# Input gates of two LSTM steps in one product, moved by DMA and ScalarE

**Profile.** The page is one execution under the profiler, slowest core; times in us unless marked ns, Lnnn a source line. Parts: engine busy times, 40 slices in busy tenths (PEclk is TensorE's granted clock), DMA queues, the critical chain, the costliest instruction groups (busy, mean ns, idle before and its releaser), DMA issues.

```text
span 1194.9 us, 76185 instructions
## 1 busy us (share of the span) xinstructions
PE 1132.1 (95%) x34490; PEld 787.2 (66%) x34490; DVE 684.5 (57%) x3223; ACT 474.5 (40%) x1677; POOL 239.8 (20%) x584
## 2 busy tenths in 40 slices
PE   4999999999999999999999999999999999979998
PEld 2677677776677677767777667667667767744443
DVE  4455555555555555555555555555555555549998
ACT  1333333333333333333333333333333333329887
POOL 1011111111111111111111111111111111119997
PEclk9999999999999999999999999999999999989999
DMA  5000000000000000000000000000000000001222
GB/s 227 5 14 13 13 12 13 13 14 13 11 14 13 11 13 13 13 14 12 13 13 13 11 14 13 10 14 13 14 10 14 13 13 12 9 22 45 74 77 73
DMA packets 25459, 28.15 MB, mean 24 GB/s; under 512 B 3248, under 2 KB 20016, under 8 KB 24624
## 3 DMA queue, kind: packets, MB, share of 16 engines
q1 hardware_dynamic: 24416, 21.84, 5.7%
q10 hardware_dynamic: 720, 1.44, 0.3%
HBM read 19.08 MB, written 4.19 MB: 19 GB/s over the span
## 4 chain that ended last, share of the span: by engine, by line
PE 84%; DVE 6%; ACT 4%; issue 3%; DMA 2%; POOL 0%; SPq 0%; POOLq 0%; DVEq 0%
PE bank L753 23%; PE bank L778 19%; PE bank L879 9%; PE bank L733 9%; PE bank L771 8%; PE bank L722 5%; PE bank L725 4%; ACT tg L409 4%; DVE masked L528 3%; DVE aw L541 2%; PE bank L793 1%; PE bank L786 1%; DMA xa<-in_x_tbd 1%; PE bank L761 1%; PE bank L742 1%
## 5 line engine op out<-in xcount | busy, mean ns | idle before, releaser
L778 PE MATMUL bank<-vals,aw 128*8 128x128 f32 (+3 forms) x8192 | 296.6, 273 | 1.5 <-issue 1.3
L753 PE MATMUL bank<-keys,hT 128*8 128x154 f32 (+3 forms) x8192 | 290.8, 293 | 0.2 <-DVE hT L548 0.2
L753 PEld LDWEIGHTS bank<-keys,hT 128*8 128x8 f32 (+3 forms) x8192 | 200.9, 88 | 60.6 <-DVE hT L548 0.7
L778 PEld LDWEIGHTS bank<-vals,aw 128*8 128x8 f32 (+3 forms) x8192 | 201.9, 89 | 5.1 <-issue 3.0
L404 ACT ACTIVATE expo<-masked,neg_max 128x154 f32<-128x154 f32 x256 | 108.7, 425 | 201.7 <-DVE neg_max L528 201.7
L418 ACT ACTIVATE ctx_attn<-bank,bo 128x32 f32<-128x32 f32 x256 | 73.5, 287 | 272.0 <-PE bank L786 263.8
L557 DVE TENSOR_SCALAR vs<-bank,rden 128x128 f32<-128x128 f32 x256 | 89.8, 351 | 111.1 <-PE bank L778 94.6
L541 DVE TENSOR_TENSOR aw<-bank,cst 128x64 f32<-128x64 f32 x256 | 57.5, 224 | 132.0 <-PE bank L764 131.7
L528 DVE CUSTOM_DVE_ANT_0 masked<-bank,cst 128x154 f32<-128x154 f32 x256 | 81.7, 319 | 75.2 <-PE bank L753 69.2
L326 POOL TENSOR_SCALAR ve<-mv 128x1 f32<-128x1 f32 x64 | 14.2, 222 | 515.4 <-DVE mv L471 515.4
L733 PE MATMUL bank<-wg,ctx_attn 128*32 128x128 f32 x2032 | 112.5, 284 | 3.6 <-issue 1.5
(11 more groups left out here) (101 smaller groups left out, 1616.7 us busy)
## 6 DMA issues: line engine op xcount, KB each, us to landing
ctx_attn<-in_ctx_dup SPq DMA_DIRECT2D x4, 1024.0 KB, 12.8
xb<-in_x_tbd SPq DMA_DIRECT2D x64, 64.0 KB, 1.8
xo<-in_x_tbd SPq DMA_DIRECT2D x16, 256.0 KB, 2.7
out<-res SPq DMA_DIRECT2D x16, 256.0 KB, 2.0
xa<-in_x_tbd SPq DMA_DIRECT2D x63, 64.0 KB, 1.8
wf<-in_w_gates ACTq DMA_DIRECT2D x1, 832.0 KB, 12.2
ew<-in_expert_w SPq DMA_DIRECT2D x1, 512.0 KB, 15.4
bi<-in_b_ih ACTq DMA_DIRECT2D x1, 256.0 KB, 3.8
```

What stands on the lines that cost most here:

```text
L753: last = mm(ps_row[g][rows_of(j, width), :], pair_of(hT[g], j * NP + i, i), keys[:, g * J * NP + j * NP + i, :], start=(i == NP - 1), stop ...
L778: last = mm(ps_val[g][rows_of(j, width), :], pair_of(aw[g], j * NP + i, i), vals[:, g * J * NP + j * NP + i, :], start=False, stop=(i == 0 ...
```

**Old kernel.**

| quantity | value |
|---|---|
| time, median of 2 runs | 1199.99 us (1197.94 to 1202.03) |
| profiled execution, own time | 1196.69 us |
| profiled execution, span | 1194.9 us |
| PE (TensorE matmul) busy | 1132.1 us, 95%, 34490 instructions |
| DVE (VectorE) busy | 684.5 us, 57% |
| ACT (ScalarE) busy | 474.5 us, 40% |
| POOL (GpSimd) busy | 239.8 us, 20% |
| chain of waits, by engine | PE 84%, DVE 6%, ACT 4%, issue 3%, DMA 2% |
| granted TensorE clock, mean | 0.996 |

**Reference program.**

```python
def step(carry, x_t):
    h, c, attn = carry
    inp = jnp.concatenate([x_t, attn], axis=-1)
    gates = inp @ W_ih.T + b_ih + h @ W_hh.T + b_hh
    i, f, g, o = jnp.split(gates, 4, axis=-1)
    c = sigmoid(f) * c + sigmoid(i) * tanh(g)
    h = sigmoid(o) * tanh(c)
    q = h @ Wq.T                                   # attend(h)
    alpha = softmax(einsum('bc,bsc->bs', q, context))
    ctx = einsum('bs,bsc->bc', alpha, context)
    attn = tanh(concatenate([ctx, h], axis=-1) @ Wout.T + b_out)
    return (h, c, attn), attn
# x: (64, 128, 128); xs = layernorm(x) over time; all widths are 128
x = x + scan(step, zeros, layernorm(x))
x = x + experts(layernorm(x))     # top 2 of 8, gates from the mean over time, gelu
```

**Modification.** The x part of the gates, with the bias, is computed for two steps (128 rows: two steps by 64 sequences) in two products of 256 columns whose stationary operand is xT. The result lies in bank 7 with the 128 rows on partitions; ScalarE copies it to SBUF, sixteen DMA transfers spread it into the layout of the gates, and for each step and half ScalarE copies it into the gates' bank, where the h and attention products are added. The layer norm of x runs further ahead, the attention accumulator moves to banks 2 and 3, the transposes of y and z to banks 5 and 4, and the product of hT with wh for half 0 stands between two groups of value products.

```diff
-        ps_atT = [bank[g][:, 128:128 + NB] for g in range(G)]
+        ps_atT = [bank[2 + g][:, 384:384 + NB] for g in range(G)]
...
-        ps_y = bank[7][:, 0:128]
-        ps_zT = bank[7][:, 128:256]
+        ps_zT = bank[4][:, 128:256]
+        ps_y = bank[5][:, 128:256]
+        ps_xg = bank[7][:, :]
...
+            def spread(n):                                   # SyncE
+                sp.wait_ge(s_xe, n + 1)
+                if n >= 2:
+                    for g in range(G):
+                        sp.wait_ge(s_in[g], 2 * n - 2)
+                for ug in range(U * G):
+                    for q in range(J):
+                        sp.dma_start(x_gates[n % 2][32 * q:32 * q + 32, ug, :],
+                                     x_rows[32 * ug:32 * ug + 32, 128 * q:128 * q + 128]).then_inc(s_xg[n % 2], 16)
...
+            def copy_x_rows(n):                              # ScalarE
+                act.wait_ge(s_xp, n + 1)
+                if n >= 1:
+                    act.wait_ge(s_xg[(n - 1) % 2], SPREAD * ((n - 1) // 2 + 1))
+                act.copy(x_rows[:, :], ps_xg).then_inc(s_xe, 1)
...
+            def place_x_gates(t, g):
+                if t % U == 0:
+                    act.wait_ge(s_xg[t // U % 2], SPREAD * (t // U // 2 + 1))
+                if t >= 1:
+                    act.wait_ge(s_tg, 2 * t - 1 + g)
+                act.copy(ps_gates[g], x_gates[t // U % 2][:, t % U * G + g, :]).then_inc(s_in[g], 1)
...
             for t in range(T):                               # ScalarE, the scan
+                n = t // 2
                 gates_tanh(2 * t, 0)
                 if t >= 1:
                     attn(2 * t - 1, t - 1, 1)
                 c_tanh(2 * t, 0)
+                if t + 1 < T:
+                    place_x_gates(t + 1, 0)
                 gates_tanh(2 * t + 1, 1)
                 c_tanh(2 * t + 1, 1)
-                if t % 2 == 0 and t // 2 + 1 < STEPS2:
-                    copy_xT(t // 2 + 1)
-                if t % 2 == 1 and t >= 5:
-                    store_z(t // 2 - 2)
+                if t + 1 < T:
+                    place_x_gates(t + 1, 1)
+                if t % 2 == 0 and n >= 2:
+                    store_z(n - 2)
                 exps(2 * t, 0)
                 exps(2 * t + 1, 1)
+                if n + 2 < STEPS2:
+                    if t % 2 == 0:
+                        copy_xT(n + 2)
+                    else:
+                        copy_x_rows(n + 2)
                 attn(2 * t, t, 0)
...
                 row_max(2 * t, 0)                            # VectorE, the scan
-                if t % 2 == 0:
-                    if n >= 1:
-                        ln2_add(n - 1)
-                    if n + 2 < STEPS2:
-                        ln1_stats(n + 2)
-                        ln1_mean_var(n + 2)
-                else:
-                    if n >= 1:
-                        ln2_apply(n - 1)
-                    if n + 2 < STEPS2:
-                        ln1_apply(n + 2)
+                if t % 2 == 0 and n >= 1:
+                    ln2_add(n - 1)
+                if t % 2 == 0 and n + 3 < STEPS2:
+                    ln1_apply(n + 3)
+                if t % 2 == 1 and n + 4 < STEPS2:
+                    ln1_stats(n + 4)
+                    ln1_mean_var(n + 4)
                 row_max(2 * t + 1, 1)
...
                 scale_values(2 * t, 0)
                 if t % 2 == 0 and n >= 1:
                     ln2_stats(n - 1)
                     ln2_mean_var(n - 1)
+                if t % 2 == 1 and n >= 1:
+                    ln2_apply(n - 1)
                 scale_values(2 * t + 1, 1)
...
+            def x_gate_rows(n, half):                        # TensorE
+                if half == 0:
+                    pe.wait_ge(s_xc, n + 1)
+                    if n >= 1:
+                        pe.wait_ge(s_xe, n)
+                to, part = ps_xg[:, 256 * half:256 * half + 256], slice(2 * half, 2 * half + 2)
+                mm(to, ones[:, :], b3[:, part, :, :].rearrange("p q m h -> p (q m h)"), start=True, stop=False,
+                   skip_group_check=True)
+                last = mm(to, xT[n % 2][:, :], wg[:, 0, part, :, :].rearrange("p q m h -> p (q m h)"),
+                          start=False, stop=True, skip_group_check=True)
+                if half == 1:
+                    last.then_inc(s_xp, 1)
...
-            def x_gates(t, g):                               # four bias and four x products
+            def open_gates(g):                               # once, ahead of the scan
+                mm(ps_gates[g], ident, ident, start=True, stop=True, skip_group_check=True).then_inc(s_go, 1)
...
-            def h_uses(g, is_last):
+            def h_gates(t, g):
+                pe.wait_ge(s_in[g], t + 1)
                 for q in range(J):
+                    mm(ps_gates[g][quadrant(q), :], hT[g][:, PAD:], wg[:, 2, q, :, :], start=False, stop=False,
+                       skip_group_check=True)
+
+            def h_out(g):
+                for q in range(J):
+                    mm(ps_atT[g][quadrant(q), :], wh[:, quadrant(q)], hT[g][:, PAD:], start=True, stop=False,
                        skip_group_check=True)
...
             for t in range(T):                               # TensorE, the scan
                 if t >= 1:
                     attn_gates(ka, t, 0)
-                    h_uses(1, False)
+                    h_gates(t, 1)
+                    h_out(1)
                     transpose_attn(kb - 2, 1)
-                if t + 1 < T:
-                    pe.wait_ge(s_tg, ka + 1)
-                    x_gates(t + 1, 0)
+                if t % 2 == 0 and n + 2 < STEPS2:
+                    transpose_x(n + 2)
+                if t % 2 == 0 and n >= 2:
+                    transpose_z(n - 2)
+                if t % 2 == 1 and n + 2 < STEPS2:
+                    x_gate_rows(n + 2, 0)
                 if t >= 1:
                     attn_gates(kb, t, 1)
-                if t % 2 == 0 and t // 2 + 1 < STEPS2:
-                    transpose_x(t // 2 + 1)
-                if t % 2 == 0 and t >= 2:
-                    transpose_y(t // 2 - 1, t // 2 - 2)
-                if t % 2 == 1 and t >= 5:
-                    transpose_z(t // 2 - 2, t // 2)
-                if t + 1 < T:
-                    pe.wait_ge(s_tg, kb + 1)
-                    x_gates(t + 1, 1)
+                if t % 2 == 0 and n >= 1:
+                    transpose_y(n - 1)
+                if t % 2 == 1 and n + 2 < STEPS2:
+                    x_gate_rows(n + 2, 1)
                 scores(ka, 0)
                 scores(kb, 1)
                 transpose_exp(ka, 0)
-                h_uses(0, t == T - 1)
+                if t + 1 < T:
+                    h_gates(t + 1, 0)
                 tail_values(ka, 0)
-                values(0, (3, 2))
+                values(0, (3,))
+                h_out(0)
+                values(0, (2,))
                 transpose_exp(kb, 1)
```

More of the change, by code:

```diff
@@ L38 @@
 FV = FG - 1
+SPREAD = 16 * U * G * J
 C_ID = 0
@@ L48 @@
 C_ONE = C_BIG + PC
-C_ALL = C_ONE + NB
+C_ALL = C_ONE + 128
 SLOT = (1, 2, 3, 0)
@@ L77, in constants @@
             c[32 * j + 1 - half:32 * j + R:2, C_BIG + col] = BIG
-    c[[0, 32, 64], C_ONE:C_ONE + NB] = 1
+    c[[0, 32, 64], C_ONE:C_ONE + 128] = 1
     return c
@@ L122, in xattn_moe @@
         b3 = sb("b3", [128, J, 4, 32], BF16)
-        ones = sb("ones", [128, NB], BF16)
+        ones = sb("ones", [128, 128], BF16)
         onesf = sb("onesf", [B, 128], F32)
@@ L159, in xattn_moe @@
         xT = [sb(f"xT{n}", [128, U * B], F32) for n in range(2)]
+        x_rows = sb("x_rows", [128, J * 128], F32)
+        x_gates = [sb(f"x_gates{n}", [128, U * G, 128], F32) for n in range(2)]
         y = sb("y", [128, D], F32)
@@ L232, in xattn_moe @@
         s_xc = sem("ln1_copied")
+        s_xp = sem("x_gates_summed")
+        s_xe = sem("x_gates_copied")
+        s_xg = [sem(f"x_gates_spread{n}") for n in range(2)]
+        s_in = [sem(f"x_gates_placed{g}") for g in range(G)]
+        s_go = sem("gate_banks_opened")
         s_xb = sem("xb_loaded")
@@ L288, in load_xa @@
                 sp.dma_start(xa[:, :], x_tb[n * 128:(n + 1) * 128, :]).then_inc(s_xa, 16)
+            def spread(n):
[7 more added lines that the diff above has]
+                                     x_rows[32 * ug:32 * ug + 32, 128 * q:128 * q + 128]).then_inc(s_xg[n % 2], 16)
             load_xa(1)
             load_xa(2)
+            spread(0)
+            load_xa(3)
+            spread(1)
             for n in range(STEPS2):
-                if n >= 1:
[L294 to L297, removed]
+                if n + 4 < STEPS2:
+                    load_xa(n + 4)
+                if n + 2 < STEPS2:
+                    spread(n + 2)
+                if n + 1 < STEPS2:
+                    sp.wait_ge(s_y, n + 1)
+                    sp.dma_start(xb[:, :], x_tb[(n + 1) * 128:(n + 2) * 128, :]).then_inc(s_xb, 16)
             def load_x(tile):
@@ L334, in rstd2, with add_z @@
```

(131 more changed lines are left out.)

**Effect.** Slower: a run takes 13.6% more time than it did.

The kernel became slower: 1362.26 us (median of 11 runs, 1356.26 to 1372.24) against 1201.51 us, a ratio of 1.1357 with a 95% interval of 1.1322 to 1.1392.

A forecast was written before the change was run, and what follows sets the result against it. A loop of dependent operations between TensorE, ScalarE and VectorE was taken as the bound; 0.12 + 0.05 + 0.06 - 0.15, nearly 0.1 us per step, gave 10 us in 128 steps, plus a few ahead of the scan: 1211 us, range 1190 to 1230.

The forecast's parts named there:

- The transfers have about 4 us to spare: Sixteen transfers per two steps, spreading the x product into the gates' layout: claimed to have about 4 us to spare.
- Slower by over 2%: Outcome for the whole kernel: slower than before by over 2%, chance 0.23; within 2% had 0.67.
- The loop between the engines as the bound, and little gained from TensorE: In the scan, dependent operations between TensorE, ScalarE and VectorE bound a step; removing products gains about 0.15 us per step.
- The copy between the c tanh and the gate tanh, 0.12 us late: ScalarE's copy for half 0, at 0.28 us, ends 0.12 us after the gate tanh of half 1 had started.
- The hT product among the value products, 0.06 us: The hT product of half 0, moved from a wait for aw to among the value products, costs 0.06 us.
- The half product, 0.1 us late on odd steps: The 256-column half product, estimated at 0.5 us, delays half 1's attention product about 0.1 us on odd steps, 0.05 per step.
- The sum, +0.1 us per step: Terms per scan step, 0.12 + 0.05 + 0.06 - 0.15: nearly 0.1 us slower, 10 us in 128 steps.

**Why the prediction was wrong.**

The main cause of the slowdown is the serial issue of sixteen transfers on SyncE for every two steps: 14.4 us from the first issue to the last landing in the turn followed here, 11.6 of them issuing, in a circle that runs from the copy to x_rows through the placing of the x gates, the gate tanh and the scores back to the next copy to x_rows. The circle took 18.86 us where two steps had taken 15.96, and ScalarE waited 2.65 us per pair of steps for a landing, 164 us in 62 pairs against 160.8 us measured. That the two sums agree so closely is partly chance, for with this wait alone taken away only 86 us came back (the second user of the queue, below). With four transfers of 64 KB in place of sixteen of 16 KB (same bytes, the rows not spread) the kernel took 1187.2 us, where the kernel before took 1201.0; with eight of the sixteen issued by GpSimd it took 1203.7 us, where the kernel before took 1194.6.

- **"The transfers have about 4 us to spare": this step failed.** The path was seen, but the time of the transfers on it was mis-sized. The prediction doesn't show its working; rows give it. In the run with four transfers, the placing copy that needs the result starts 11.1 us after the first issue (607.56 to 618.63 us): that is the room. An x load issued by itself had taken 0.33 us on SyncE in the kernel before, and 1.8 us from issue to landing, so sixteen of that kind would land 6.8 us after the first issue and leave about 4 us. Issued one behind the other, each took 0.59 us at the median and 0.73 us on average with the gaps and the longer ones (up to 1.9 us), and the last landed 3.4 us after its own issue began (1.8 to 3.8 us in other turns). That is 14.4 us, 7.6 more than 6.8 and 3.3 beyond the room; ScalarE waited 3.12 us in that turn. The Trainium skill, "DMA: Bandwidth & Descriptors", section "Issuing engines are not separate DMA queues", calls the issuing time usually small relative to the transfer itself and the only thing that several issuing engines save. The second half agrees with the run that shared the issue with GpSimd; the first half doesn't hold here, where a transfer took 0.73 us to issue and a median of 2.2 us from issue to landing, and issuing sixteen in a row made 11.6 of the 14.4 us. Slower by over 2% had a chance of 0.23 in the prediction, but no case in it tied that to the transfers.
- **What was not seen: a second user of the queue.** The x rows of the layer norm come through the same queue, behind the sixteen. With nobody in the scan waiting for the sixteen, the kernel still took 1276.2 us, with 1.6 us per wait for those rows; with that one load moved to GpSimd's queue it took 1193.3 us. It shows in the kernel after already: in its next turn, from 618.45 us on, the chain closes through this load (632.06 us, below) and not through the placing copy.
- **The loop between the engines as the bound, and little gained from TensorE: right.** Without the transfers after the first two pairs of steps, everything else kept, the kernel took 1193.0 us, 0.7% under the kernel before, although TensorE was freed of the 0.46 us twice per step.
- **The copy between the c tanh and the gate tanh, 0.12 us late: too large.** With four transfers the copy took 0.26 us and started 0.1 us before the c tanh had ended; the gate tanh started 0.06 us after the attention product had ended, as in the kernel before (0.07 us).
- **The hT product among the value products, 0.06 us: right.** In the same run the value product behind it starts 0.06 us after it.
- **The half product, 0.1 us late on odd steps: somewhat too small.** In that run the attention product of half 1 starts 0.25 us after attention is ready on the odd step, and 0.05 us after it on the even step.
- **The sum, +0.1 us per step: the wrong sign, small.** With four transfers the scan took 1005.0 us against 1013.6, 0.07 us per step less. What gives it was not split further.

These lines carry the failed step: an x load in the kernel before, in its timeline (its issue, 0.33 us) and on its page (64 KB, 1.8 us to landing); the sixteen of the kernel after from 300 to 900 us (shortest, median and longest issue in ns); and, from its chain of waits, the load that closes the next turn.

```profile
615.75 0.33 SPq L295 DMA_DIRECT2D xb<-in_x_tbd  x1
...
xb<-in_x_tbd SPq DMA_DIRECT2D x64, 64.0 KB, 1.8
...
L309 SPq DMA_DIRECT2D x_gates<-x_rows x512: 507/592/1920, 300.2 to 894.9; - x171
...
632.06 3.81 DMA xa<-in_x_tbd
```

These lines, from the timeline of the run with four transfers (601 to 619 us), carry the three points on single terms and the room: first the odd step, then the hT product and the first issue, then the even step, and last the placing copy that needs those transfers.

```profile
602.29 0.29 ACT L473 ACTIVATE ctx_attn<-bank,bo 128x32 f32<-128x32 f32 x1
...
602.83 0.43 PE L820 MATMUL bank<-wg,ctx_attn 128*32 128x128 f32 x8
...
607.19 0.24 PE L832 MATMUL bank<-hT,wh 128*32 128x32 f32 x8
607.25 0.40 PE L865 MATMUL bank<-vals,aw 128*6 128x128 f32 x8
...
607.56 2.94 SPq L308 DMA_DIRECT2D x_gates<-x_rows  x4
...
610.30 0.29 ACT L473 ACTIVATE ctx_attn<-bank,bo 128x32 f32<-128x32 f32 x1
...
610.64 0.43 PE L820 MATMUL bank<-wg,ctx_attn 128*32 128x128 f32 x8
610.74 0.23 ACT L469 ACTIVATE tc<-tg 128x32 f32<-128x32 f32 x1 [0.16 <-DVE tg L605]
610.88 0.26 ACT L465 COPY bank<-x_gates 128x128 f32<-128x128 f32 x1
...
611.13 0.28 ACT L456 ACTIVATE tg<-bank 128x128 f32<-128x128 f32 x1
...
618.63 0.26 ACT L465 COPY bank<-x_gates 128x128 f32<-128x128 f32 x1
```

In the kernel before, the attention product ahead of the gate tanh at 613.27 us:

```profile
612.78 0.42 PE L733 MATMUL bank<-wg,ctx_attn 128*32 128x128 f32 x8
```

**What to carry to other kernels.**

Count the transfers that one queue issues between a producer and its consumer, at the time that one takes when they stand in a row (0.73 us here, not the 0.33 us of an x load alone), add the landing of the last, and compare the whole circle back to the producer with the period of the loop. Everything else that the queue issues stands behind them, so taking away one wait can uncover the next from the same queue. Where the layout allows it, use fewer and wider transfers: here one of 64 KB took as long to issue as one of 16 KB. Where it doesn't, share them with a second engine's queue: here that took 5.92 us in place of 11.64.

**What the hardware showed that was not expected.**

The issue time on SyncE went by the kind of transfer and by what went before, not by the size. The same 64 KB load of x took 0.33 us on a quiet queue (in the kernel before and with four transfers) and 0.58 us right behind the sixteen. A transfer from x_rows to x_gates took 0.51 us (16 KB) or 0.47 us (64 KB) as the first after a pause, and a median of 0.59 or 0.60 us over all.

In the turn followed above, TensorE had nothing to do for 2.76 us while half 1 waited for the last transfer and the operations behind it. Its clock then stayed at the upper level (2.4 GHz) for the first 1.1 us of work and then fell to the lower (1.2 GHz) for about 3.3 us. These windows of the kernel after (busy times of PE, PEld, DVE, ACT and POOL, then the granted clock, the DMA share and GB/s) show the idle stretch, the full clock and the half clock:

```profile
613.50:616.26 2.76, 0.00 (x0) 0.00 (x1) 0.87 (x5) 0.87 (x4) 0.00 (x0) 1.00 0.09 25
...
616.26:617.40 1.14, 1.14 (x44) 0.97 (x48) 0.54 (x4) 0.52 (x2) 0.39 (x2) 1.00 0.00 0
617.44:620.70 3.26, 3.23 (x96) 2.23 (x90) 0.82 (x6) 0.99 (x3) 0.36 (x1) 0.51 0.05 12
```

In the run in which GpSimd issued eight of the sixteen, the VectorE operation for h took 0.47 us instead of 0.19 while GpSimd was issuing, once in two steps, and on the chain between the gates and the scores. Its mean over 300 to 900 us rose from 193 to 255 ns, which in 256 of them is 16 us; the scan of that run was 12.9 us longer than the one with four transfers. That the one makes the other was not tested by itself.
